# One shared PSUM bank used ten times a group instead of thirteen, at places counted in score pieces

**Profile.** The page is one execution under the profiler, slowest core; times in us unless marked ns, Lnnn a source line. Parts: engine busy times, 40 slices in busy tenths (PEclk is TensorE's granted clock), DMA queues, the critical chain, the costliest instruction groups (busy, mean ns, idle before and its releaser), DMA issues.

```text
span 966.1 us, 14601 instructions
## 1 busy us (share of the span) xinstructions
PE 783.9 (81%) x4971; PEld 397.0 (41%) x4971; DVE 784.9 (81%) x1940; ACT 488.1 (51%) x980; POOL 344.5 (36%) x453
## 2 busy tenths in 40 slices
PE   1658858767754898888988888889888898888897
PEld 0337546455531234344343343433434334334354
DVE  5785896969649888898888988989889888898844
ACT  0333324324211265666665656666566666565663
POOL 5321374453618233323323243233232332324312
PEclk9888979989876599999999999999999999999999
DMA  6000011020132402102022020120210202200002
GB/s 198 29 1 1 1 33 33 1 67 0 34 66 65 67 2 35 20 16 35 1 34 34 2 35 10 26 35 1 36 20 15 34 3 34 34 2 2 2 23 66
DMA packets 26905, 27.80 MB, mean 29 GB/s; under 512 B 3024, under 2 KB 20304, under 8 KB 26704
## 3 DMA queue, kind: packets, MB, share of 16 engines
q1 hardware_dynamic: 26832, 26.87, 13.9%
HBM read 18.08 MB, written 8.39 MB: 27 GB/s over the span
## 4 chain that ended last, share of the span: by engine, by line
PE 57%; DVE 23%; ACT 11%; issue 6%; POOL 2%; ACTq 0%; DVEq 0%; POOLq 0%
PE PC L775 13%; PE PB L750 12%; PE PA L739 9%; DVE PA L1566 7%; ACT area L1124 7%; PE PD L797 5%; PE PA L628 3%; PE PA L620 2%; PE PD L815 2%; DVE area L1464 2%; ACT area L1060 2%; PE PA L582 2%; PE PD L807 2%; DVE area L1432 1%; DVE area L1385 1%
## 5 line engine op out<-in xcount | busy, mean ns | idle before, releaser
L1124 ACT ACTIVATE area<-PB 128x512 f32<-128x512 f32 (+1 forms) x608 | 323.3, 577 | 230.9 <-PE PB L750 229.5
L1566 DVE CUSTOM_DVE_ANT_0 PA<-PA,strip 128x896 f32<-128x896 f32 (+7 forms) x512 | 380.7, 773 | 60.9 <-PE PA L739 60.7
L1290 POOL TENSOR_SCALAR_AFFINE_SELECT area<-area 128x256 f32<-128x256 f32 (+1 forms) x224 | 98.4, 443 | 412.3 <-ACT area L1124 412.3
L739 PE MATMUL PA<-area 96*128 96x512 bf16 (+3 forms) x768 | 202.8, 340 | 37.8 <-DVE area L1566 35.2
L750 PE MATMUL PB<-area 99*128 99x512 bf16 (+3 forms) x768 | 211.0, 332 | 13.0 <-ACT area L1124 9.6
L775 PE MATMUL PC<-area 128*32 128x512 f32 (+3 forms) x1536 | 164.3, 500 | 0.1
L750 PEld LDWEIGHTS PB<-area 99*128 99x128 bf16 x768 | 67.3, 98 | 133.7 <-ACT area L1124 100.7
L739 PEld LDWEIGHTS PA<-area 96*128 96x128 bf16 x768 | 70.2, 99 | 109.3 <-DVE area L1566 65.5
L556 PE MATMUL PC<-ident,area 128*128 128x128 f32 x128 | 22.8, 307 | 71.6 <-DVE area L1464 42.0
L1566 DVE DVE_READ_ACCUMULATOR2_ANT area<- 128x1 f32 x512 | 71.6, 140 | 0.0
L797 PE MATMUL PD<-w_gu,area 128*128 128x176 f32 x256 | 53.7, 332 | 15.0 <-ACT area L1060 14.7
(11 more groups left out here) (145 smaller groups left out, 1122.4 us busy)
## 6 DMA issues: line engine op xcount, KB each, us to landing
qparts<-area SPq DMA_DIRECT2D x24, 128.0 KB, 2.4
kparts<-area SPq DMA_DIRECT2D x24, 128.0 KB, 2.4
area<-qparts SPq DMA_DIRECT2D x16, 192.0 KB
area<-kparts SPq DMA_DIRECT2D x16, 192.0 KB
x_all<-in SPq DMA_DIRECT2D x4, 512.0 KB, 4.2
area<-qparts SPq DMA_DIRECT2D x16, 128.0 KB
area<-kparts SPq DMA_DIRECT2D x16, 128.0 KB
out<-area SPq DMA_DIRECT2D x8, 256.0 KB, 2.3
```

The costliest lines, as they stand in the source:

```text
L739: last = mm(PA[:, max_bank(u) + s0 // 512, 0:sw], qst[par][0:KA, j, tb * P:(tb + 1) * P], kst[par][0:KA, j, s0:s0 + sw], start=True, stop= ...
L1124: av(probs[:, k % SLOTS, hp * p:hp * (p + 1), off:W], PB[:, (BEFORE[k] + p) % 2, 0:hp * w].rearrange("p (h t) -> p h t", h=hp), ACT.Exp).t ...
L1290: nc.gpsimd.affine_select(out=pr, in_=pr, pattern=[[0, HG // nm], [1, P]], compare_op=ALU.is_ge, fill=0.0, base=0, channel_multiplier=-1). ...
L1566: v.tensor_tensor_reduce(scores, scores, strip[:, T - w:T], 1.0, -3.4e38, ALU.add, ALU.max, mx[:, tb // CT, tb % CT, j:j + 1]).then_inc(ma ...
```

**Starting point.**

| | before |
|---|---|
| median of 3 runs | 967.94 us (967.03 to 970.35) |
| the profiled execution's own time | 967.83 us |
| its span | 966.1 us |
| TensorE busy | 783.9 us (81%) |
| VectorE busy | 784.9 us (81%) |
| ScalarE busy | 488.1 us (51%) |
| GpSimd busy | 344.5 us (36%) |

**Computes.**

```python
xn = layernorm(x)
x = x + attn1(xn) + ffn1(xn)

# attn1: 16 heads of 8, after RMS norm and rope
scores  = einsum('bthd,bshd->bhts', q, k) / sqrt(8) + causal
out     = einsum('bhts,bshd->bthd', softmax(scores), v) @ Wo

# ffn1: every factor quantized to FP4 in blocks of 16
h       = silu(fp4(xn) @ fp4(w_gate).T) * (fp4(xn) @ fp4(w_up).T)   # 352 wide
ffn_out = fp4(h) @ fp4(w_down).T
```

**Patch.** The thirteen uses of `PD` a group become ten (the turned input and the maxima of the next group share one): gate and up for both tiles, 1408 columns, are cut at every 512 columns into three uses instead of four; the six turned blocks of hidden activations are split 4 and 2 instead of 3 and 3; the turned maxima lie in the other half of the bank, so that they share a use with the turned input. The places are no longer middles and ends of steps, but score pieces `e` counted through the group. ScalarE now copies the turned attention outputs to SBUF (`ot`, two buffers), from which VectorE normalizes them; the unturned outputs (`oc`) have two buffers also. The down product and its addition move from step 0 to the end of step 5, and the turn of the hidden activations from the middle and end of step 10 to the ends of step 9 and near step 10's end.

```diff
-        oc = w2([W])
-        gub = w2([2, FT, I1])
+        gub = w2([FT, 2 * I1])
+        oc = [w2([W]) for _ in range(2)]
+        ot = [w2([CT * HG, D + 1]) for _ in range(2)]
...
             def gate_up(n, u):
-                i, z = u // 2, u % 2
-                for g in range(2):
-                    last = mm(PD[:, g * IH:(g + 1) * IH], xqT[:, i * P:(i + 1) * P],
-                              w_gu[:, g * I1 + z * IH:g * I1 + (z + 1) * IH], start=True, stop=True)
+                f0, f1 = u * 512, min(u * 512 + 512, FT * 2 * I1)
+                for i in range(FT):
+                    a0, a1 = max(f0, i * 2 * I1), min(f1, (i + 1) * 2 * I1)
+                    if a0 < a1:
+                        last = mm(PD[:, a0 - f0:a1 - f0], xqT[:, i * P:(i + 1) * P],
+                                  w_gu[:, a0 - i * 2 * I1:a1 - i * 2 * I1], start=True, stop=True)
                 last.then_inc(gu_ready, 1)
...
-            def turn_h(n, i):
+            def turn_h(n, z):
...
+                for b in range(4 * z, min(4 * z + 4, FT * IB)):
+                    i, m = b // IB, b % IB
...
             def pe_group(n, par, first, final):
-                def middle(k):
-                    if k == 1:
-                        if not first:
-                            pe.wait_ge(x2_ready, n)
...
-                    if k == 10:
...
-                            pe.wait_ge(mT_ready, 2 * n + 3)
-                        turn_h(n, 0)
-                def end(k):
-                    if k == 0 and not first:
-                        down(n - 1)
-                    if k == 1:
-                        pe.wait_ge(mT_ready, 2 * n + 2)
-                        gate_up(n, 0)
...
-                    if k == 10:
-                        pe.wait_ge(hT_ready, FT * n + 1)
-                        turn_h(n, 1)
+                def after(e):
+                    if e == 3:
...
+                            pe.wait_ge(hT_ready, FT * n)
+                        turn_m(n, 1)
+                    if e == 7:
+                        pe.wait_ge(mT_ready, 2 * n + 2)
+                        pe.wait_ge(xqT_ready, n + 1)
+                        gate_up(n, 0)
+                    if e == 11:
+                        pe.wait_ge(gu_taken, 3 * n + 1)
+                        gate_up(n, 1)
+                    if e == 15:
+                        pe.wait_ge(gu_taken, 3 * n + 2)
+                        gate_up(n, 2)
+                    if e == 18 and not first:
+                        pe.wait_ge(gu_taken, 3 * n + 3)
+                        down(n - 1)
+                    if e == 22 and not first:
+                        pe.wait_ge(x2_ready, n)
+                        turn_o(2 * n - 1)
+                    if e == 25 and not final:
...
+                        turn_xq(n + 1)
+                        turn_m(n + 1, 0)
+                    if e == 28:
...
+                        turn_o(2 * n)
+                    if e == 32:
+                        pe.wait_ge(ot_ready, 2 * n + 1)
                         turn_h(n, 0)
+                    if e == 35:
                         pe.wait_ge(hT_ready, FT * n + 1)
                         turn_h(n, 1)
...
+            def take_ot(k):
+                act.wait_ge(o_turned, k + 1)
+                if k > 1:
+                    act.wait_ge(o_ready, k - 1)
+                av(ot[k % 2][:, :, :], PD[:, :].rearrange("p (z e) -> p z e", e=32)[:, :, 0:D + 1],
+                   ACT.Copy).then_inc(ot_ready, 1)
...
             def act_group(n, par, first, final):
+                def after(p):
+                    if p == 4:
+                        take_m(n, 1)
+                    if p == 6 and not first:
+                        take_o(n - 1, 1)
+                    if p == 8:
                         take_gu(n, 0)
+                    if p == 12:
                         take_gu(n, 1)
+                    if p == 16:
                         take_gu(n, 2)
...
+                        av(sg[:, :, :], gub[:, :, 0:I1], ACT.Tanh, scale=0.5).then_inc(tanh_ready, 1)
+                    if p == 18:
+                        take_o(n, 0)
+                    if p == 23 and not first:
+                        take_ot(2 * n - 1)
+                    if p == 26 and not final:
                         take_xq(n + 1)
+                        take_m(n + 1, 0)
+                    if p == 29:
+                        take_ot(2 * n)
+                    if p == 33:
+                        take_h(n, 0, first)
+                    if p == 36:
+                        take_h(n, 1, first)
...
             def dve_group(n, par, first, final):
-                    if k == 1 and not first:
+                    if k == 6 and not first:
                         add_ffn(n - 1)
-                    if k == 6 and not first:
+                    if k == 8 and not first:
                         norm_o(n - 1, 1)
-                    if k == 8:
+                    if k == 10:
                         norm_o(n, 0)
```

More of the change, by code:

```diff
@@ L329, in build @@
         o_ready = sem("o_ready")
+        ot_ready = sem("ot_ready")
         stacks_set = sem("stacks_set")
@@ L758, in turn_m @@
                 for i in range(CT):
-                    last = tr(PD[0:3 * HG, 0:W // 2].bitcast(BF16)[:, i * P:(i + 1) * P],
+                    last = tr(PD[0:3 * HG, W // 2:W].bitcast(BF16)[:, i * P:(i + 1) * P],
                               mp[:, c, i].rearrange("p r j -> p (r j)"), identb[:, :])
@@ L782, in turn_o @@
                 for i in range(CT):
-                    last = tr(PD[:, i * P:(i + 1) * P], oc[:, i * P:(i + 1) * P], ident[:, :])
+                    last = tr(PD[:, i * P:(i + 1) * P], oc[k % 2][:, i * P:(i + 1) * P], ident[:, :])
                 last.then_inc(o_turned, 1)
@@ L793, in gate_up @@
             def gate_up(n, u):
-                i, z = u // 2, u % 2
-                for g in range(2):
-                    last = mm(PD[:, g * IH:(g + 1) * IH], xqT[:, i * P:(i + 1) * P],
-                              w_gu[:, g * I1 + z * IH:g * I1 + (z + 1) * IH], start=True, stop=True)
+                f0, f1 = u * 512, min(u * 512 + 512, FT * 2 * I1)
[4 more added lines that the diff above has]
+                                  w_gu[:, a0 - i * 2 * I1:a1 - i * 2 * I1], start=True, stop=True)
                 last.then_inc(gu_ready, 1)
-            def turn_h(n, i):
+            def turn_h(n, z):
                 pe.wait_ge(hq_ready, n + 1)
-                if isinstance(n, int) and n == 0:
+                if n == 0:
                     pe.wait_ge(hq_padded, 1)
-                for m in range(IB):
-                    last = tr(PD[:, m * P:(m + 1) * P], hq[:, i, m * P:(m + 1) * P], ident[:, :])
+                for b in range(4 * z, min(4 * z + 4, FT * IB)):
+                    i, m = b // IB, b % IB
+                    last = tr(PD[:, (b - 4 * z) * P:(b - 4 * z + 1) * P], hq[:, i, m * P:(m + 1) * P], ident[:, :])
                 last.then_inc(h_turned, 1)
@@ L848, in pe_group @@
             def pe_group(n, par, first, final):
-                def middle(k):
-                    if k == 1:
-                        if not first:
-                            pe.wait_ge(x2_ready, n)
-                        pe.wait_ge(xqT_ready, n + 1)
-                        turn_m(n, 1)
-                    if k == 6 and not final:
+                def after(e):
+                    if e == 3:
+                        if first:
+                            pe.wait_ge(xqT_ready, 1)
+                            pe.wait_ge(mT_ready, 1)
+                        else:
+                            pe.wait_ge(hT_ready, FT * n)
+                        turn_m(n, 1)
+                    if e == 7:
+                        pe.wait_ge(mT_ready, 2 * n + 2)
+                        pe.wait_ge(xqT_ready, n + 1)
+                        gate_up(n, 0)
[12 more added lines that the diff above has]
+                    if e == 25 and not final:
@@ L857, in middle @@
                         if first:
-                            pe.wait_ge(gu_taken, 4 * n + 4)
+                            pe.wait_ge(gu_taken, 3 * n + 3)
                         else:
-                            pe.wait_ge(o_ready, 2 * n)
+                            pe.wait_ge(ot_ready, 2 * n)
                         turn_xq(n + 1)
-                    if k == 7:
+                        turn_m(n + 1, 0)
+                    if e == 28:
                         if final:
-                            pe.wait_ge(o_ready, 2 * n)
+                            pe.wait_ge(ot_ready, 2 * n)
@@ L865, in middle @@
                         else:
                             pe.wait_ge(xqT_ready, n + 2)
+                            pe.wait_ge(mT_ready, 2 * n + 3)
                         turn_o(2 * n)
-                    if k == 10:
-                        if final:
-                            pe.wait_ge(o_ready, 2 * n + 1)
-                        else:
-                            pe.wait_ge(mT_ready, 2 * n + 3)
```

(71 more changed lines are left out.)

**After the run.** Run time went up by 2.6%.

The kernel became slower: 993.66 us (median of 4 runs, 991.15 to 993.79) against 967.49 us (966.55 to 970.35), a ratio of 1.0261 with a 95% interval of 1.0245 to 1.0278. It was forecast at 957 us, faster. The span of the profiled execution grew from 966.1 to 991.9 us. The shared bank is used ten times a group after the change; before it was twelve times, and not thirteen as the title has it: two turns of maxima, one of the feed-forward input, four of gate and up, two of hidden activations, one down product and two turns of outputs.

A forecast was written before the change was run, and what follows sets the result against it. Neither TensorE nor VectorE was full (353 and 352 of 400 us); they held each other up through the score buffers. 2.0 less 1.2 us a group, times 16, is 13 us, less some 2 us: 957 us, range 942 to 971.

The forecast's parts named there:

- Both waits at the shared bank vanish: TensorE's waits for ScalarE's copies, before gate-and-up (14.7 us) and before the second hidden-activation turn (13.6 us), should nearly vanish.
- 2.0 us a group gained: In each attention group, the two vanished waits plus perhaps 0.2 us from fewer gate-and-up multiplies, if all of it counted.
- The turn waits about 1.2 us: At the first hidden-activation turn, TensorE waits for GpSimd up to 1.9 us, cut to about 1.2 by another output turn.
- the wait would count: At the early hidden-activation turn, TensorE's wait costs time because VectorE already starves there, 1.05 us before the change.
- The sum of 0.8 us a group gained: Per attention group, 2.0 us gained less 1.2 us of new wait; 13 us over 16 groups.
- The strongest case for slower: Hidden chain starts no earlier, turn waits 2.5 us a group, removed waits partly hidden behind VectorE: about 974 us; slower 0.18.

**Why the prediction was wrong.**

**The main cause.** The change moved the turn of the hidden activations two score pieces earlier, ahead of its input, which VectorE and then GpSimd make. TensorE stood 1.55 us before it in 14 groups, and behind the wait its granted clock fell to half, for about 3.4 us, in 13 of them; in the first group it stood 1.88 us and was at half for 6.8 us. Moving the turn back by two pieces, with the second turn and ScalarE's copies put later too and everything else of the change kept, took the kernel from 993.7 to 943.1 us. Filling the wait with useless turns, which left the turn where it was, kept the clock at 1.00 and gave 969.0 us. So the early turn cost 50.5 us: 25.9 for the wait and 24.7 for the clock behind it. The rest of the change gains 24.8 us on the 967.9 us of the kernel before, and 26 us of loss remain.

**Both waits at the shared bank vanish: right.** It was predicted that the waits for ScalarE's copies ahead of gate and up and between the two turns of the hidden activations would go. They totalled 28.3 us before (300 to 930 us), and neither is among the waits after.

**2.0 us a group gained: somewhat too large.** The prediction took all of the vanished waits as gain. Without the early turn a group took 37.63 us against 39.24, a gain of 1.6 us. TensorE's waits for VectorE's row maxima rose meanwhile from 35.2 to 41.3 us over the groups, 0.4 us a group, which is about the difference; no run tests that by itself.

**The turn waits about 1.2 us: the mechanism right, the size too small.** From GpSimd's passes and the place of the scores the prediction found that the turn would come ahead of its input, and put the wait at 1.9 us less 0.6 us for one more turn of outputs in between (which is 1.3, rather than the 1.2 it went on with). It was 1.55 us. That the wait would count, since VectorE starves there, was right too: the group that kept its clock took 39.32 us, 1.7 more than without the early turn.

**The sum of 0.8 us a group gained: the step that failed.** It priced the wait at its own length. The clock behind it, not in the sum at all, cost another 1.6 us: within the changed kernel itself a group that kept its clock took 39.32 us and one that did not 40.88. With the measured terms the sum is 1.6 us gained less 1.6 for the wait, which leaves nothing, as the kernel with the filled wait shows (969.0 us against 967.9); less 1.6 to 1.7 for the clock it is a loss of 1.6 to 1.7 us a group, as the 40.9 us against 39.24 show. The strongest case for slower, 974 us, had a longer wait, 2.5 us, and a smaller gain, and no clock in it either; the range ended at 971.

**What was not the cause.** VectorE's normalization of the outputs, now from SBUF, took 1.71 us beside GpSimd's pass instead of 0.29 us. Moved behind GpSimd's passes in the kernel with the turn moved back, it gave 943.8 us against 943.1: nothing. Moved in the kernel as changed it made the time worse, 1005.4 us, with the wait at the turn grown from 1.55 to 1.92 us.

**What to carry to other kernels.**

Before moving a consumer earlier, lay its new place beside the end of its producer's chain in the timeline, on whichever engine that chain ends: here the change without the early turn, ten uses of the bank in place of twelve at new places, gained 25 us, and the turn two pieces too early lost 50. Price a new hole in TensorE's work, a stretch in which it stands idle, by the wait and by the clock behind it; in this kernel the clock doubled the price. A stretched instruction on another engine next to the hole, 1.4 us a group here, is not shown to be the cause by having the right size: undo it alone, and once more with the hole closed.

**What the runs showed that was not expected.**

- In the changed kernel the clock fell after 13 of 14 holes of some 1.55 us. It did not fall after holes of 0.57 us behind the useless turns, nor after the holes of 0.91 us ahead of the second turn in the kernel before. With the normalizations alone moved, the holes were 1.92 us, and the clock fell after 12 of 14. What tells the spared groups from the others was not found.
- Half clock lasted some 3.4 us in 13 groups of the changed kernel and 6.8 us in its first, whose hole was 1.88 us. Behind the holes of 1.92 us it lasted 3.4 us ten times and 6.8 us twice.
- 128 useless matmuls, about 1.0 us of them a group, made a kernel 24.7 us faster.
- A VectorE multiply of 128 columns with both inputs in SBUF took 1.71 us beside a GpSimd pass (two inputs, 704 columns) that began 0.11 us ahead of it, and ended 0.15 us behind that pass. Beside GpSimd's selects it took 0.29 us.
